# Delta attention: where the first two chunks' lower blocks and GpSimd's root are issued

### Which function is being tuned?

```python
q = _causal_depthwise_conv(jnp.einsum('btd,kd->btk', x, Wq), conv_q)
k = _causal_depthwise_conv(jnp.einsum('btd,kd->btk', x, Wk), conv_k)
v = _causal_depthwise_conv(jnp.einsum('btd,kd->btk', x, Wv), conv_v)
q, k = _l2norm(q), _l2norm(k)
beta = jax.nn.sigmoid(x @ Wb.T)
g = -jnp.exp(A_log) * jax.nn.softplus(x @ Wa.T + dt_bias)
def step(S, inputs):
    q_t, k_t, v_t, g_t, b_t = inputs
    S = S * jnp.exp(g_t)[..., None, None]
    kv = jnp.einsum('bhk,bhkv->bhv', k_t, S)
    u = b_t[..., None] * (v_t - kv)
    S = S + jnp.einsum('bhk,bhv->bhkv', k_t, u)
    o_t = jnp.einsum('bhk,bhkv->bhv', q_t * scale, S)
    return (S, o_t)
```

### What does the change do?

TensorE issues the lower blocks of chunk 0 after projection tile 4 and those of chunk 1 after tile 5; the last two square sums move to between the later chunks. ScalarE takes chunk 0's Exp ahead of the last key or query tile's SiLU. VectorE's loop is written the same way, which leaves its order as it was. GpSimd makes two chunks' gate rows before the root of the sequence before, instead of one.

```diff
-SCALE_AT, RECIP_AT = 5, 3
+SCALE_AT, RECIP_AT, BLOCKS_AT = 5, 3, 4
...
@@ TensorE, project
                     tile(n)
                     if n >= 2:
                         square_sums(i, n - 2)
-                for c in range(TT):
+                    if n >= BLOCKS_AT:
+                        lower_blocks(i, n - BLOCKS_AT)
+                for c in range(2 * GC - BLOCKS_AT, TT):
+                    square_sums(i, 2 * GC - TT + c)
                     lower_blocks(i, c)
-                    if c < 2:
-                        square_sums(i, 2 * GC - 2 + c)
...
@@ ScalarE, project
                     first_tap(n)
                     activate(n - 1)
+                    if n >= BLOCKS_AT + 1:
+                        decays(n - BLOCKS_AT - 1)
                 activate(2 * GC - 1)
-                for c in range(TT):
+                for c in range(2 * GC - BLOCKS_AT - 1, TT):
                     decays(c)
-                    if c >= 1:
-                        gather(i, c - 1)
+                    gather(i, c - 1)
...
@@ GpSimd, project
                     decay_rows(i, c)
-                    if c == 0 and tail is not None:
+                    if c == 1 and tail is not None:
                         roots(tail)
...
@@ VectorE, project
+                    if n >= BLOCKS_AT + 1:
+                        lower_blocks(i, n - BLOCKS_AT - 1)
-                for c in range(TT):
+                for c in range(2 * GC - BLOCKS_AT - 1, TT):
                     lower_blocks(i, c)
```

### What did one profiled run look like?

The page is one execution under the profiler, slowest core; times in us unless marked ns, Lnnn a source line. Parts: engine busy times, 40 slices in busy tenths (PEclk is TensorE's granted clock), DMA queues, the critical chain, the costliest instruction groups (busy, mean ns, idle before and its releaser), DMA issues. The chain is left out here.

```text
span 3940.0 us, 54707 instructions
## 1 busy us (share of the span) xinstructions
PE 3276.0 (83%) x19159; PEld 1806.9 (46%) x19200; DVE 2441.5 (62%) x4887; ACT 1380.4 (35%) x2821; POOL 1121.2 (28%) x984
## 2 busy tenths in 40 slices
PE   5778878788777279999499989989989558999998
PEld 3646646556556034444244444444444223444443
DVE  5566776676676668887666666666666586333232
ACT  4244343343342333333233433443443343111121
POOL 2133133232232357777410110101101064111111
PEclk9789898888898589999789989989989779999999
DMA  3000000000000200000100000000000031000000
GB/s 129 1 1 1 1 0 0 0 0 0 0 0 1 86 1 0 0 0 0 55 1 1 1 1 1 1 1 1 1 1 1 18 83 33 11 21 11 11 11 22
DMA packets 27644, 50.23 MB, mean 13 GB/s; under 512 B 3640, under 2 KB 8504, under 8 KB 27448
## 3 DMA queue, kind: packets, MB, share of 16 engines
q1 hardware_dynamic: 27448, 47.77, 3.8%
HBM read 39.37 MB, written 8.39 MB: 12 GB/s over the span
## 5 line engine op out<-in xcount | busy, mean ns | idle before, releaser
L1775 PE MATMUL ra_o<-ra_prob,ra_val 128*64 128x512 f32 (+3 forms) x1024 | 333.9, 474 | 0.0
L1940 DVE TENSOR_REDUCE ra_mx<-ra_s 128x1 f32<-128x128 f32 (+3 forms) x512 | 238.9, 489 | 120.8 <-PE ra_s L1732 110.7
L2337 DVE SCALAR_TENSOR_TENSOR fp_h<-fp_up,fp_silu 128x512 f32<-128x512 f32 x88 | 60.8, 691 | 394.4 <-issue 196.7
L2293 POOL TENSOR_TENSOR fp_h_lo<-fp_h,fp_h_hi 128x512 f16<-128x512 f32 x88 | 108.5, 1233 | 513.9 <-ACT fp_h_hi L2269 513.9
L1728 PE MATMUL ra_s<-ra_kT,ra_qT 64*128 64x128 f16 (+3 forms) x512 | 179.0, 354 | 72.2 <-DVE ra_mx L1940 57.7
L1775 PEld LDWEIGHTS ra_o<-ra_prob,ra_val 128*64 128x64 f32 x1024 | 138.7, 146 | 175.2 <-issue 146.2
L1859 ACT ACTIVATE ra_prob<-ra_t 128x512 f32<-128x512 f32 (+3 forms) x512 | 188.5, 436 | 48.0 <-PE ra_t L1748 46.5
L1375 PE MATMUL tf_y<-tf_w,tf_h_lo 128*128 128x512 bf16 x512 | 194.0, 379 | 11.9 <-DVE tf_h_lo L1495 10.5
L1450 POOL TENSOR_TENSOR tf_sq<-tf_h 128x512 f32<-128x512 f32 x120 | 178.3, 1486 | 80.7 <-DVE tf_h L1490 79.5
L2223 PE MATMUL fp_gate<-fp_xT_hi,fp_w_hi 128*128 128x512 f16 x352 | 140.8, 400 | 71.5 <-POOL fp_w_lo L2124 70.7
L1395 PE MATMUL tf_z<-tf_xT_hi,tf_w 128*128 128x512 f16 x512 | 195.3, 381 | 1.4 <-DVE tf_xT_lo L213 1.4
(11 more groups left out here) (420 smaller groups left out, 9104.4 us busy)
## 6 DMA issues: line engine op xcount, KB each, us to landing
fp_words<-fp_words SPq DMA_DIRECT2D x33, 256.0 KB
io_x<-x SPq DMA_DIRECT2D x8, 1024.0 KB, 14.4
out<-io_x SPq DMA_DIRECT2D x8, 1024.0 KB, 4.3
fp_scl<-fp_scales SPq DMA_DIRECT2D x33, 128.0 KB
tq_stage<-W_fc_T SPq DMA_DIRECT2D x16, 256.0 KB, 5.9
tq_stage<-W_proj_T SPq DMA_DIRECT2D x16, 256.0 KB, 3.2
dq_stage<-w_delta SPq DMA_DIRECT2D x4, 774.0 KB, 8.1
rq_stage<-w_qkv SPq DMA_DIRECT2D x4, 768.0 KB, 6.9
```

Of the source, the lines that this page charges most:

```text
L1775: mm = pe.matmul(o_ps[rows(h), k * P:T], val[:, k, h, :], prob[:, h % 2, k, k * P:T], start=(k == 0), stop=(k == TT - 1))
L1940: dve.reduce_max(mx[:, g % 2, t, h % GRP:h % GRP + 1], s_ps[t % 2][:, 0:(t + 1) * P], AX).then_inc(ev["mx_ready"].sem, 1)
```

### How long did it take before?

| | |
|---|---|
| median of 3 runs | 3941.06 us (3940.58 to 3942.74) |
| the profiled execution's own time | 3941.94 us |
| its span | 3940.0 us |
| granted TensorE clock, mean | 0.896 |
| TensorE matmul busy | 3276.0 us (83%) |
| VectorE busy | 2441.5 us (62%) |
| ScalarE busy | 1380.4 us (35%) |
| GpSimd busy | 1121.2 us (28%) |

### What was expected?

The prediction took VectorE's inversion, almost without idle time, as the bound: what delays it delays the end, eight times. 8 times 1.8 us is 14 us, so 3954 us, range 3944 to 3964.

### Faster or slower?

The edit cost 1.4% of the run time.

| | before | after |
|---|---|---|
| median | 3941.53 us (3940.58 to 3942.74, 4 runs) | 3995.41 us (3987.87 to 4001.80, 4 runs) |
| ratio to before | | 1.0136, 95% interval 1.0117 to 1.0155 |
| the profiled execution's own time, its span | 3941.94 us, 3940.0 us | 3987.87 us, 3986.0 us |
| granted TensorE clock, mean | 0.896 | 0.882 |

The change makes the kernel 53.9 us slower (1.4%). The profiled execution of after is the shortest of its four, so the trace explains 46.0 us of span; the other three took 5.5 to 13.9 us more and have no trace. A granted clock of 1.00 is 2.4 GHz here, and 0.50 is 1.2 GHz.

A forecast was written before the change was run, and what follows sets the result against it.

The forecast's parts named there:

- The last key or query tile has no slack and moves by 2.0 us: Projection: the first chunk's lower blocks go ahead of TensorE's last key or query tile and take 2.0 us there.
- The output scaling and the first block move with it: Projection on VectorE: output scaling and the first chunk come later by about the 2.0 us of the last tile.
- The second block is ready some 1 us later than before, behind ScalarE's two further table loads: Projection: two more table loads, 2.56 us, put the second chunk's Exp end near 542.9; only about 1 us of idle goes.
- The fourth block, and with it the inversion, comes 1.8 us later: End of the projection: the fourth chunk, projection tile, gather and inversion come some 1.8 us later in each sequence.
- The third and fourth blocks follow in the old rhythm, and part of the loss may be caught by a shorter half-speed stretch: Projection: third and fourth chunks keep their old rhythm; a shorter half-speed stretch of TensorE may catch part of 14 us.
- What delays the inversion delays the end by as much: 8 times 1.8 is 14 us: Whole kernel: VectorE inverts almost without idle time, so each sequence's 1.8 us delay reaches the end, 14 us over eight.
- GpSimd's later root costs nothing: GpSimd: the later root adds no time, as it ends some 6 us before the scaling needs it.
- The direction: Whole kernel: slower by over 0.2%, chance 0.74; within 0.2%, chance 0.18; faster by over 0.2%, chance 0.08.

### Why was the prediction wrong?

The main cause of the loss is TensorE's clock in the delta attention, which depends on when its work runs and not only on what the work is. The change shifts the projection by some tenths of a microsecond to 2 us, the stretches at 1.2 GHz then fall on and last over other work, and each sequence takes 160.4 us instead of 153.6, at a mean granted clock of 0.83 instead of 0.88. The same 841 matmuls of a sequence keep TensorE busy 7.0 us longer. With none of the change in it, the kernel before plus a delay of 1.9 us ahead of the inversion on VectorE settles at the same 160.43 us a sequence, on average over two that alternate, and takes 58.1 us more than before (the change: 53.9 us); with a delay of 2.84 us it takes 71.6 us more. That settles the scan, the stretch from the inversion to the next sequence's gate: a delay with none of the change slows it. For the 2.95 us in the projection the cause is read from the trace, where TensorE is at half speed for about 10 us instead of 3.5; no run holds the clock fixed. What speaks for it is that with TensorE's new issue order alone the same instructions of the projection take 34.43 and 39.24 us in turn, at a granted clock of 0.85 and 0.74. Nor does every delay slow the scan: with only ScalarE's new order it started 75.51 us after the gate, later than in the changed kernel (75.04 us; 72.18 before), and took 81.45 us at a clock of 0.87, as before.

The Trainium skill ("TensorE: Matmul & The Clock Gate", Part 1) states that the hardware that sets this clock watches activity in windows that are free-running and do not start anew with a kernel. The runs fit that: the scans of before and after are equal in work and clock for 45 us and then part, at 0.76 against 0.50 over 6 us.

Point by point:

- *The last key or query tile has no slack and moves by 2.0 us.* Right: VectorE's last taps start 1.94 us later, counted from the gate.
- *The output scaling and the first block move with it.* Missed: the scaling took 1.96 us instead of 3.24, so the first block starts only 0.49 us later. GpSimd was not writing gate rows at the time.
- *The second block is ready some 1 us later than before, behind ScalarE's two further table loads.* Roughly right: it starts 0.56 us later and waits for ScalarE's Exp, and two table loads of 1.28 us each came with ScalarE's new order, as said.
- *The fourth block, and with it the inversion, comes 1.8 us later.* This term does not follow from the steps ahead of it: with the second block 1 us late and the third and fourth in the old rhythm, the fourth is 1 us late too, and the sum 8 us. Measured, it starts 2.96 us later.
- *The third and fourth blocks follow in the old rhythm, and part of the loss may be caught by a shorter half-speed stretch.* This is the step that failed first. The stretch became longer, about 10 us instead of 3.5. The third chunk's key products took 1.65 us instead of 0.94, VectorE stood idle 3.33 us instead of 1.20 ahead of the third block, and the projection lost 2.95 us instead of 1.8.
- *What delays the inversion delays the end by as much: 8 times 1.8 is 14 us.* This is the step that failed by most. The inversion did pass the delay on (39.97 us against 40.06), but the scan behind it added 4.00 us a sequence, which the sum did not have at all. Of the 6.86 us more in each sequence, 2.95 are the projection's, 4.00 the scan's, and the inversion gives back 0.09. No term stood for TensorE's clock in stages that the change does not touch.
- *GpSimd's later root costs nothing.* Right: alone it gave a ratio of 1.0002 (0.9993 to 1.0012).
- *The direction.* Right, but with a size of 13 us, a quarter of the 53.9 measured, and in good part by luck: ahead of the longer half-speed stretch only 0.56 us a sequence were lost, 4.5 us in all. The rest came, by the trace, with the clock, from which the forecast hoped for a gain.

The parts do not add up, which fits this cause: TensorE's new issue order alone costs 48.8 us, ScalarE's alone 32.0 us, GpSimd's later root alone 0.6 us (within its interval of none), all of them together 53.9 us.

What stays open: by which rule a stretch of half speed ends sooner or later, and so which delay costs much and which nothing. With 13 unused products in the 3.1 us that TensorE waits for the first chunk's Exp, the half speed moved to other work, later or earlier in the sequence by turns, and the kernel took 4000.61 us. Also not seen in a trace are the longer executions of the changed kernel (up to 4001.80 us, where the profiled one took 3987.87).

### What carries over to other kernels?

Where TensorE works in short bursts between waits and its granted clock goes up and down in each round, a change of one or two microseconds can't be priced by the chain of durations alone: the range has to hold several more microseconds a round, also for stages that the diff does not touch. The edits tried here cost from 0 to 10.2 us a round, and none came out faster. To find out whether a loss belongs to the change or to its timing, add a plain delay of about the same size to the old kernel, and try more than one size, as not every shift costs the same. Compare the granted clock of stretches with the same work before looking for waits.

### What did the runs show of the hardware?

- A plain delay of 1.9 us on VectorE costs 6.8 us a sequence, and one of 2.84 us costs 10.2 us. Most of it lies in the scan, 4.9 and 7.9 us, where the granted clock is 0.79 and 0.76 instead of 0.87 for the same work. With ScalarE's new order alone the scan came later by 3.3 us and lost nothing (81.45 us at 0.87).
- The unchanged kernel has a longer time too: of its 24 runs two took 3984.12 and 3982.87 us, at a granted clock of 0.881, and the other 22 took 3936.57 to 3947.50 us (five of them beside those two, at 0.895 to 0.896). The two have no trace, so it is not shown that they lose their time in the same place. All four runs of the changed kernel are longer than either.
- The same code can alternate from sequence to sequence: with TensorE's new issue order alone the projection takes 34.43 and 39.24 us in turn, and two sequences together 320.84 to 320.86 us each time.
- VectorE's output scaling (128x384 f32 from two operands in SBUF) took 0.49 us each where GpSimd was idle and about 1.1 us each where GpSimd wrote gate rows all the time: 1.96, 3.24 and 4.50 us for four, with none, part and all of it overlapped. GpSimd in the kernel after, idle until 550.75, and then in the kernel with ScalarE's part alone, busy from 529.43:

```profile
550.75 3.18 POOL L918 TENSOR_TENSOR da_scan<-da_mats,da_gp 128x384 f16<-128x384 f32 x4 [5.91 <-PE da_b L555]
```

```profile
529.43 7.59 POOL L917 TENSOR_TENSOR da_scan<-da_mats,da_gp 128x384 f16<-128x384 f32 x8 [4.60 <-PE da_b L555]
```

  The scalings ran from 548.61 to 550.57 and from 531.04 to 535.54. The Trainium skill ("GPSIMD Engine Reference", Specifications) states that GpSimd shares its SBUF interfaces with VectorE, with contention for VectorE's instructions that have two SBUF inputs; these traces agree.
